# One fp32 product a tile for sums and squares, and 28 more counted groups, in a graph network kernel

### What is the reference?

```python
def _mlp(h, W, b, gamma, beta):
    h = relu(h @ W + b)
    mu = mean(h, axis=0); var = mean(square(h - mu), axis=0)      # over all nodes or all edges
    return gamma * (h - mu) * rsqrt(var + EPS) + beta

# layer 1, on h = max(layernorm(x), 0)
node_feat = _mlp(h, W_node, ...)
edge_feat = _mlp(edge_attr, W_edge, ...)                          # 4 features an edge
message = _mlp(concat([h[src], h[dst], edge_feat], axis=1), W_msg, ...)
x = x + segment_sum(message, dst) + node_feat

# layer 2, on h = max(layernorm(x), 0)
features = segment_sum((h @ W_gcn)[src] * (dinv[src] * dinv[dst])[:, None], dst)   # with dinv = rsqrt(degree)
x = x + h + relu(features @ W1 + b1) @ W2 + b2
```

### What does the change do?

Each message tile now has four fp32 products, one for each column of 128 edges, summed in one bank. Their fixed operand is the messages with a column of ones (97 columns), the moving one the one-hot matrix beside the same messages (32 + 96 columns); so the first 32 columns of the result are the window's sums, and the diagonal of the other 96 the sums of the squares. Square, accumulation, copies of the diagonal blocks and fold are gone; VectorE adds the 96 x 96 block to an accumulator, and its diagonal is taken once at the end. The banks freed give counts two pairs of banks, while the edge product has one bank and the sums one. 100 groups instead of 72 are counted beside the messages (a group in 8 tiles instead of 11, up to three count tiles in a step), so that 24 instead of 48 are left for the second layer, and the last 30 groups instead of 34 are gathered there (155 message tiles instead of 176). The second layer's order has two ticks for each count tile, six gather buffers, and a bank of its own for the gathered tiles.

```diff
-EARLY = 11
-NEARLY = 72
-STREAMS = 3
+EARLY = 8
+NEARLY = 100
+PER_STEP = -(-GT // EARLY)
+MB = 3
+STREAMS = 5
 COUNT_MAX = 15.5
-TAIL = 34
-TR = 4
+TAIL = 30
+TR = 6
+AHEAD = 4
...
-        msg = sb("msg", [P, 2, SUP, C + 1])
+        mo = sb("mo", [P, MB, SUP, W + C + 1])
+        mo_flat = mo[:, :, :, :].rearrange("p b t f -> p (b t f)")
+        oh = mo_flat[:, 0:4 * SUP * W].rearrange("p (b t w) -> p b t w", b=4, t=SUP)
+        msg = mo_flat[:, 4 * SUP * W:4 * SUP * W + 2 * SUP * (C + 1)].rearrange("p (b t f) -> p b t f", b=2, t=SUP)
         sq = sb("sq", [P, 2, SUP, C])
         acc = sb("acc", [P, SUP, C])
-        oh = sb("oh", [P, 4, SUP, W])
...
         def ps_r(k):
-            return bank[k % 2][0:C, :]
+            return bank[0][0:C, :]
 
         def ps_m(k):
-            return bank[2 + k % 2][:, 0:SUP * C].rearrange("p (t c) -> p t c", t=SUP)
+            return bank[1 + k % 2][:, 0:SUP * C].rearrange("p (t c) -> p t c", t=SUP)
 
         def ps_s(k):
-            return bank[4 + k % 2][:, 0:SUP * (C + 1)]
-
-        def ps_f(k):
-            return bank[2 + k % 2][0:C + 1, SUP * C:SUP * C + W]
-
-        def last_message(k):
-
-            return min(k, SV - 1)
+            return bank[3][0:C + 1, 0:W + C]
+
+        def ps_e(n):
+            return psum[:, (4 + n % 2 * 2) * 512:(6 + n % 2 * 2) * 512].rearrange("p (b f) -> p b f", b=2)[:, :, 0:HB]
...
-                if t == 3 and n >= 8:
-                    g.wait_ge(f_mm.sem, f_mm.at(n - 7))
...
-            pe.wait_ge(r_ok.sem, r_ok.at(MT * i + k - 2))
+            pe.wait_ge(r_ok.sem, r_ok.at(MT * i + k - 1))
...
-            act.wait_ge(s_mm.sem, s_mm.at(MT * i + k - 2))
-            act.wait_ge(m_sq.sem, m_sq.at(MT * i + k - 2))
-            act.activation(msg[:, k % 2, :, 0:C], pre[:, k % 2, :, :], ACT.Relu).then_inc(m_ok.sem, 1)
-
-        def square(act, i, k):
-            if msgs.absent(i, k):
-                return
-            act.wait_ge(m_ok.sem, m_ok.at(MT * i + k))
-            act.wait_ge(m_acc.sem, m_acc.at(MT * i + k - 2))
-            act.activation(sq[:, k % 2, :, :], msg[:, k % 2, :, 0:C], ACT.Square).then_inc(m_sq.sem, 1)
-
-        def accumulate(dve, i, k):
-            if msgs.absent(i, k):
-                return
-            dve.wait_ge(m_sq.sem, m_sq.at(MT * i + k))
-            dve.wait_ge(m_acc.sem, m_acc.at(MT * i + k - 1))
-            dve.tensor_tensor(acc[:, :, :], acc[:, :, :], sq[:, k % 2, :, :], ALU.add).then_inc(m_acc.sem, 1)
+            act.wait_ge(s_mm.sem, s_mm.at(MT * i + k - MB))
+            act.activation(mo[:, k % MB, :, W:W + C], pre[:, k % 2, :, :], ACT.Relu).then_inc(m_ok.sem, 1)
 
         def sum_edges(pe, i, k):
 
...
                 return
             pe.wait_ge(m_ok.sem, m_ok.at(MT * i + k))
             pe.wait_ge(oh_ok.sem, oh_ok.at(MT * i + k))
-            pe.wait_ge(d_ok.sem, d_ok.at(MT * i + k - 2))
-            pe.matmul(ps_s(k), oh[:, k % 4, :, :].rearrange("p t w -> p (t w)"),
-                      msg[:, k % 2, :, :].rearrange("p t c -> p (t c)"), start=True, stop=True).then_inc(s_mm.sem, 1)
-
-        def keep_blocks(act, i, k):
-
-            if msgs.absent(i, k):
-                return
-            act.wait_ge(s_mm.sem, s_mm.at(MT * i + k))
-            act.wait_ge(f_mm.sem, f_mm.at(MT * i + k - 2))
+            pe.wait_ge(s_add.sem, s_add.at(MT * i + k - 1))
+            if MT * i + k == 0:
+                pe.wait_ge(one_ok, MB)
             for t in range(SUP):
-                ins = act.activation(diag[t * W:(t + 1) * W, k % 2, :],
-                                     ps_s(k)[t * W:(t + 1) * W, t * (C + 1):(t + 1) * (C + 1)], ACT.Copy)
-            ins.then_inc(d_ok.sem, 1)
-
-        def fold_blocks(pe, i, k):
-
-            if msgs.absent(i, k):
-                return
-            pe.wait_ge(d_ok.sem, d_ok.at(MT * i + k))
-            pe.wait_ge(s_add.sem, s_add.at(MT * i + k - 2))
-            pe.wait_ge(m_pre.sem, m_pre.at(last_message(MT * i + k + 2)))
-            pe.matmul(ps_f(k), diag[:, k % 2, :], sel, start=True, stop=True).then_inc(f_mm.sem, 1)
+                ins = pe.matmul(ps_s(k), mo[:, k % MB, t, W:W + C + 1], mo[:, k % MB, t, 0:W + C],
+                                start=(t == 0), stop=(t == SUP - 1))
+            ins.then_inc(s_mm.sem, 1)
 
         def add_window(dve, i, k):
             if msgs.absent(i, k):
                 return
             base = dve.value_load(base_i[:, bass.ds(MT * i + k, 1)], min_val=0, max_val=N - 1)
-            dve.wait_ge(f_mm.sem, f_mm.at(MT * i + k))
-            dve.wait_ge(m_mm.sem, m_mm.at(last_message(MT * i + k + 4)))
+            dve.wait_ge(s_mm.sem, s_mm.at(MT * i + k))
             dve.wait_ge(s_add.sem, s_add.at(MT * i + k - 1))
             if MT * i + k == 0:
                 dve.wait_ge(m0, 2)
             cols = sT[0:C + 1, bass.ds(base, W)]
-            dve.tensor_tensor(cols, cols, ps_f(k), ALU.add).then_inc(s_add.sem, 1)
-
-
-        def early_tile(k, second):
+            dve.tensor_tensor(cols, cols, ps_s(k)[:, 0:W], ALU.add)
+            dve.tensor_tensor(msum, msum, ps_s(k)[0:C, W:W + C], ALU.add).then_inc(s_add.sem, 1)
+
+
+        def early_tile(k, place):
 
             e, m = k // EARLY, k % EARLY
-            j = 2 * m + second
-            if not 0 <= e < NE or j >= GT:
+            j = GT * m // EARLY + place
...
-                        edge_product(pe, i, k)
                         early_counts(pe, MT * i + k, 0)
-                        fold_blocks(pe, *msgs.earlier(i, k, 6))
                         message_product(pe, *msgs.earlier(i, k, 2))
                         early_counts(pe, MT * i + k, 1)
+                        edge_product(pe, i, k)
                         sum_edges(pe, *msgs.earlier(i, k, 4))
-                    msgs.run(pe, step, 6)
+                        for place in range(2, PER_STEP):
+                            early_counts(pe, MT * i + k, place)
+                    msgs.run(pe, step, 4)
...
+                        for place in range(1, PER_STEP):
+                            early_keep(act, MT * i + k - 1, place)
+                            if place == 1:
+                                edge_relu(act, *msgs.earlier(i, k, 1))
                         early_store(act, MT * i + k - 1)
-                        edge_relu(act, *msgs.earlier(i, k, 1))
                         message_relu(act, *msgs.earlier(i, k, 3))
                         early_keep(act, MT * i + k, 0)
-                        square(act, *msgs.earlier(i, k, 3))
-                        keep_blocks(act, *msgs.earlier(i, k, 5))
-                    msgs.run(act, step, 5)
+                    msgs.run(act, step, 3)
...
+                        add_window(dve, *msgs.earlier(i, k, 5))
                         add_gathered(dve, *msgs.earlier(i, k, 2))
                         onehot_T(dve, i, k)
                         window_rows(dve, i, k)
                         early_keys(dve, MT * i + k + 1)
                         early_onehots(dve, MT * i + k + 1, 0)
-                        accumulate(dve, *msgs.earlier(i, k, 3))
                         early_peak(dve, MT * i + k - 2)
                         early_onehots(dve, MT * i + k + 1, 1)
-                        add_window(dve, *msgs.earlier(i, k, 6))
-                        onehot(dve, *msgs.earlier(i, k, 1))
-                    msgs.run(dve, step, 6)
+                        onehot(dve, *msgs.earlier(i, k, 2))
+                        for place in range(2, PER_STEP):
+                            early_onehots(dve, MT * i + k + 1, place)
+                    msgs.run(dve, step, 5)
+                    dve.wait_ge(s_add.sem, s_add.at(SV - 1))
+                    dve.tensor_tensor(msum, msum, ident[0:C, 0:C], ALU.mult).then_inc(q_acc, 1)
...
-        LQ, EQ = 12, 9
-        J_SUM, J_PART, J_PLACE, J_ADD = 4, 18, 19, 1
-        E_PART, E_PLACE, E_ADD = 11, 12, 15
-        ALL = ND * GT
-        starts = [4 + e * (ALL + GT - 24) // NE for e in range(NE)]
+        TT = 2
+        TG = TT * GT
+        ALL = ND * TG
+        LQ, L_PART, L_PLACE, L_ADD = 24, 30, 32, 34
+        EQ, E_PART, E_PLACE, E_ADD = 9, 10, 12, 14
+        late_ends = [(w + 1) * TG + 4 for w in range(ND)]
+        starts = [4 + e * (ALL + TG - 24) // NE for e in range(NE)]
         NTB = d.NTB
         turns = [b * ALL // NTB for b in range(NTB)]
+        T_HOT, T_ADD = 8, 4
+        assert TT * SUP <= turns[2] and min(starts[2] - starts[0], TG) > E_ADD
+        END = max(starts[-1] + E_ADD, late_ends[-1] + L_ADD, turns[-1] + T_ADD) + 1
...
-        def ps_tail(b):
-
-            return bank[2 * (turns[b] % 3)][0:H, HB:HB + W]
...
+        ps_tail = bank[4][0:H, 0:W]
 
         def tail_gather(g, b):
             if b >= TR:
                 g.wait_ge(t_mm, b - TR + 1)
             first = (d.first + b) * SUP
             for t in range(SUP):
-                if b >= 2:
-                    g.wait_ge(a_mm, turns[b - 2] + t + 1)
+                if b >= AHEAD:
```

(176 more changed lines are left out.)

21 lines of the change are left out of this document (9 added, 12 removed).

### What did one profiled run look like?

How to read it: one execution, slowest core, us unless ns; L and a number is a source line. 1 busy time by engine, 2 the same in 40 slices (tenths; PEclk the granted TensorE clock), 3 DMA queues, 4 the chain that set the end, 5 groups by cost and what they waited for, 6 DMA issues and landing times. The chain is left out here.

```text
span 5577.2 us, 120252 instructions
## 1 busy us (share of the span) xinstructions
PE 4397.2 (79%) x31200; PEld 2921.9 (52%) x31200; DVE 3919.5 (70%) x12541; ACT 4248.7 (76%) x10444; POOL 3939.3 (71%) x4070
## 2 busy tenths in 40 slices
PE   6787847777777777777777777777777989999988
PEld 5321114544445544545554454454555767777877
DVE  3699957777777777777777777777775656666665
ACT  3587848888888888888888888888886346666664
POOL 3777766777777777777777777777776456766763
PEclk7555558888888888888888888889887579999998
DMA  4644423333333333333333333333333133333433
GB/s 144 217 138 132 138 84 105 110 108 110 98 109 107 110 108 108 109 108 110 108 108 109 108 109 108 110 108 108 109 109 99 40 110 129 129 129 124 134 129 124
DMA packets 362642, 640.67 MB, mean 115 GB/s; under 512 B 155252, under 2 KB 227460, under 8 KB 352500
## 3 DMA queue, kind: packets, MB, share of 16 engines
q1 hardware_dynamic: 206652, 317.61, 17.5%
q0 software_dynamic: 125872, 170.41, 12.9%
q10 hardware_dynamic: 29448, 144.96, 7.0%
HBM read 459.24 MB, written 173.28 MB: 113 GB/s over the span
## 5 line engine op out<-in xcount | busy, mean ns | idle before, releaser
L1010 POOL DMA_INDIRECT gbuf<-a_tab,src_i x2672 | 2619.2, 980 | 831.5 <-issue 707.8
L1237 ACT ACTIVATE x_all<-psum 128x588 fp8e4<-128x588 f32 x1512 | 1050.1, 694 | 394.2 <-PE psum L1223 376.0
L1223 PE MATMUL psum<-x_all 128*128 128x294 bf16 x3024 | 713.2, 322 | 792.5 <-DVE x_all L1212 530.4
L1110 DVE TENSOR_TENSOR pre<-psum,gbuf 128x384 f32<-128x384 f32 x806 | 449.4, 558 | 913.3 <-PE psum L1097 586.5
L1097 PE MATMUL psum<-rhs,lhs 128*128 128x96 f32 x6448 | 1045.2, 314 | 0.0
L1097 PEld LDWEIGHTS psum<-rhs,lhs 128*128 128x128 f32 x6448 | 927.0, 221 | 1.8
L2020 POOL DMA_INDIRECT sq<-t_tab,src_i x704 | 693.0, 984 | 304.7 <-PE psum L2076 169.6
L1223 PEld LDWEIGHTS psum<-x_all 128*128 128x128 bf16 x3024 | 227.1, 106 | 1093.1 <-DVE x_all L1212 977.1
L1151 ACT ACTIVATE x_all<-psum 32x97 f32<-32x97 f32 x3224 | 770.2, 239 | 29.7 <-PE psum L1141 1.0
L1141 PE MATMUL psum<-msg,oh 128*128 128x388 f32 x1612 | 785.3, 574 | 0.0
L643 POOL DMA_INDIRECT gbuf<-a_tab,src_i x536 | 510.5, 952 | 225.1 <-issue 162.2
(11 more groups left out here) (260 smaller groups left out, 7142.2 us busy)
## 6 DMA issues: line engine op xcount, KB each, us to landing
adj_tab<-x_all ACTq DMA_DIRECT2D x72, 1568.0 KB
gbuf<-a_tab,src_i POOLq DMA_INDIRECT x3224
x_all<-dst_row SPq DMA_DIRECT2D x806, 64.0 KB
nf<-adj_tab SPq DMA_DIRECT2D x36, 896.0 KB
x_all<-attr_parts SPq DMA_DIRECT2D x403, 72.0 KB
x_all<-adj_tab SPq DMA_DIRECT2D x36, 800.0 KB
x_all<-attr_parts ACTq DMA_DIRECT2D x795, 36.0 KB
gbuf<-adj_tab SPq DMA_DIRECT2D x36, 768.0 KB
```

The lines of the kernel that those rows point to most:

```text
L1010: g.indirect_dma_start(gbuf[:, k % 4, t, :], None, a_tab[:, :], bass.IndirectOffsetOnAxis(ap=src_i[:, first + t:first + t + 1], axis=0)).t ...
L1223: ins = pe.matmul(bank[6 + b][:, 0:HB], low_e[:, n % 2, :], key_e[:, n % 2, b * HB:(b + 1) * HB], start=True, stop=True)
L1237: act.activation(stage[:, e % 2, :, j * SLOT:(j + 1) * SLOT].rearrange("p (b h) s -> p b h s", b=2), counts.rearrange("p b (h s) -> p b h ...
```

### How long did it take before?

| | before |
|---|---|
| median of 3 runs | 5586.94 us (5581.58 to 5589.83) |
| the profiled execution | 5578.88 us, span 5577.2 us, mean granted clock 0.822 |
| busy: PE / PEld / DVE / ACT / POOL | 79% / 52% / 70% / 76% / 71% |
| gathers of the message stage (L1010) | 2672, 2619.2 us busy, 980 ns each |
| gathers of the second layer (L2020) | 704, 693.0 us busy, 984 ns each |

### What happened to the run time?

Change in run time: -3.3%.

The changed kernel takes 5405.1 us (5403.0 to 5406.5), the one before 5588.4 us in the same comparison: a ratio of 0.967, interval 0.966 to 0.968, so 183 us or 3.3% faster.

The account below looks back on a forecast made before the run. It took GpSimd's gathers to bound the message stage (no gain or loss) and TensorE the second layer: about 140 us off there, plus 5 to 10 us from key preparation, giving 5,435 us, range 5,375 to 5,490.

Parts of the forecast that it names:

- the sign: Whole kernel: faster with chance 0.92, same 0.02, slower 0.06.
- The message stage would not move: Message stage: GpSimd's gathers bind it at 4.27 us a tile; removed work and extra counts bring no gain or loss.
- The new fp32 product: Message stage, TensorE: 1.73 us a tile by columns, adding 0.46 us; with extra counts some 4.1 us, under 4.27.
- the danger named in the forecast: Message stage: TensorE overtakes the gathers; 4.6 us a tile costs 270 us, time about 5,710 us; slower had chance 0.06.
- The work that leaves the second layer: Second layer, TensorE: 504 counts and 21 gathered tiles go, 4 groups of 98 blocks come; 120 us off.
- slower parts: Second layer: at the whole 1,040 us stage's pace, which has slower parts, the gain is about 140 us, not 120.
- GpSimd fits under it: Second layer: 620 gathers at 1.25 us, 775 us, fit under the 900 us left.
- Halved key preparation: Key preparation: halving it brings another 5 to 10 us.

### Why was the prediction right about the stage and the sign, and short of the size?

**What moved.** The kernel went from 5588 to 5405 us. All of it lies in the second layer's sums, which went from 1002 to 817 us. Two causes make it up. About 116 us is TensorE work that left the layer, by prices from the spacing of its starts (0.25 us a count tile, 0.043 a block of sums, 0.37 a gathered tile): above all 504 count tiles, counted beside the messages instead. Some 60 us is the new pacing of the gathers (four tiles ahead of TensorE with six buffers instead of two and four): alone in the old kernel it brought 64.6 us, and putting the old pacing back into the changed kernel cost 50 us. With the pacing equal in both kernels the sums still differ by 122 us (939 and 817, new pacing) and 125 us (1002 and 877, old pacing), close to the 116 us by prices. So the worth of the pacing hardly depends on the rest, and the two together make the 185 us.

**The message stage would not move: right.** The forecast read GpSimd's gathers with their issue time as 97% of the stage and booked neither a gain for the removed square, accumulation, copies and fold, nor a loss for the extra counts. ScalarE's busy time fell from 865 to 688 us in 1000 and TensorE's rose from 772 to 821, and the gathers kept their pace, 779 and 778 in 1000 us. Leaving one gather of four out, 668 in all, took 706 us off the kernel: 1.06 us each, more than the 0.98 us for which a gather is busy. The Trainium skill's page Perfetto Trace Analysis, section Identifying the Most-Contended Engine, uses occupancy to find the bottleneck among VectorE, ScalarE and GpSimd. By that, ScalarE, with 865 of 1000 us before the change, would have come first and GpSimd, with 763, after it; the measurement decides otherwise, as GpSimd also spends the gap of some 0.3 us ahead of nearly every gather, which is not counted as busy.

**The new fp32 product: too dear in the forecast.** It was priced by columns from the message product, 1.73 us a tile. It measured 1.27 us of busy time (294.6 us for 232 tiles), hardly more than the message product with 96 columns (280.5 us, 1.21 us). By the spacing of starts it is 0.96 us for 0.88. So 128 moving columns for 96 did not cost a third more; the fixed operand had 97 columns for 128 and each pass its own weight load, and which of these made up for it was not tried. TensorE came to 3.5 us of busy time a tile, not 4.1. Nothing hung on it, as 4.28 us were given by the gathers; the danger named in the forecast, TensorE overtaking the gathers, was further off than it looked.

**The work that leaves the second layer: right.** The forecast had 120 us at the pace of one dense stretch; the same prices give 116 us over the whole layer.

**The step that was mis-sized** is the next one: 20 us on top of that, as an estimate, for "slower parts". Measured: the layer took 138 us more than TensorE's prices before the change and 69 us after it, so that term was 69 us. Most of that was not a slow pace but a wait: before, the products of gathered tiles stood for 53.2 us for a cause that the profile calls "issue", after for 11.4. The diff changed its cause in plain sight (how many tiles the gathers run ahead), and the forecast gave the pacing no term. With the new pacing alone in the old kernel that wait was 1.9 us.

**GpSimd fits under it: true, but with nothing to spare.** The forecast had 775 us of gathers under a stage of 900 us, from one of 1,040; the sums took 1002 us before. The stage came down to 817 us and the gathers took 799. With 34 gathered groups instead of 30 the sums took 907 us and the kernel was 81 us slower, with TensorE waiting for gathers; with 26 it was 42 us slower, with the gathers waiting for TensorE. At 30 both are level, so the cut of four gathered groups was needed for the gain, not an aside.

**Halved key preparation, 5 to 10 us: missed.** The stage of keys and node table took 222 us before and 220 after.

**Not settled.** With only 72 groups counted beside the messages the changed kernel took 5680 us, slower than the old one: in the second layer a counted group then costs 10.4 us (292 us for 28 groups) where TensorE's price is 5.3 for its count tiles. So the new layout of that layer was no gain with 52 groups left in it. That two pairs of banks for the counts instead of three do it is argued from TensorE's waits for VectorE and ScalarE ahead of the counts (108 us where there had been 18, of some 145 us more beyond its prices), not shown; the new order of its work is a rival that no run sets apart.

### What carries over to other kernels?

Price a stage by the spacing of starts on its engine, set the sum against the stage's length, and look for the owner of the difference before estimating it away: here 138 of 1002 us, nearly half of it a pacing distance. Read an engine that issues gathers by busy time and issue gap together: here they filled 97% of the stretch at a busy share of 76%, and that engine set the pace. When a change moves work between two engines, vary the split by a step to each side: here both neighbours were slower, by 81 and 42 us, which shows the balance better than a busy share.

### What did the runs show of the hardware?

The profile's busy time of TensorE hides waits. A count tile shows 0.41 us of busy time, but the next work starts after 0.25 us; in the kernel before, the second layer showed TensorE 92% busy (918 of 1002 us) while 14% of its length (138 of 1002 us) was beyond its work. The Trainium skill's page Perfetto Trace Analysis, in its opening note, says that matmul busy time is a bad metric for how close a kernel is to its roofline, because matmuls are pipelined; this trace agrees that it overstates the work, with these numbers.

In the message stage the granted clock was 0.86 and 0.88 with TensorE busy for 772 and 821 us in 1000, and 1.00 (the full 2.4 GHz) with 914 us when a fourth of the gathers was left out. So a stage freed from another engine also got a faster TensorE. The mean clock of a whole run is no guide, though: runs of the kernel before came out at 0.82 and at 0.89 with the same time (5586.2 and 5586.3 us). In the traces such a difference lies in the first 730 us, where the records show 0.5 (1.2 GHz, in the changed kernel) or 1.0 (2.4 GHz, in the same with the old pacing), with the same busy time of TensorE (203.8 and 204.0 us from 250 to 500 us).

Where GpSimd waits for nobody, a gather keeps it for 0.94 to 0.99 us and some 0.3 us pass before the next, in both stages, though the rows have 384 bytes in one and 128 in the other: 1.26 to 1.29 us from one start to the next.
